# A transformer layer on eight cores: load order, where two groups are convolved, and who rounds the weights

**Trace summary.** The page is one execution under the profiler, slowest core; times in us unless marked ns, Lnnn a source line. Parts: engine busy times, 40 slices in busy tenths (PEclk is TensorE's granted clock), DMA queues, the critical chain, the costliest instruction groups (busy, mean ns, idle before and its releaser), DMA issues.

```text
span 1238.9 us, 24480 instructions; the slowest of 8 cores (1228.7 to 1238.9 us)
## 1 busy us (share of the span) xinstructions
PE 1079.7 (87%) x7802; PEld 748.6 (60%) x7802; DVE 990.3 (80%) x1774; ACT 798.0 (64%) x1273; POOL 128.3 (10%) x380
## 2 busy tenths in 40 slices
PE   0126676489999999999999999999999999999887
PEld 0114465366776766767767677676766776766433
DVE  2766457788989898888989898989898988878873
ACT  1348989867585767576767667676757585545630
POOL 0100402020202011010201020202010200000000
PEclk9998788889999999999999999999999999999999
DMA  8747824501011111121111212111101001111112
GB/s 233 261 180 235 275 103 155 216 20 51 24 65 35 69 35 69 35 69 35 64 41 35 69 35 69 35 69 35 70 34 51 23 34 35 35 35 35 68 49 71
DMA packets 23453, 97.90 MB, mean 79 GB/s; under 512 B 2848, under 2 KB 5536, under 8 KB 17952
## 3 DMA queue, kind: packets, MB, share of 16 engines
q1 hardware_dynamic: 23328, 96.35, 22.7%
HBM read 79.56 MB, written 16.78 MB: 78 GB/s over the span
## 4 chain that ended last, share of the span: by engine, by line
PE 75%; DVE 6%; ACT 6%; DMA 6%; issue 5%; SPq 1%; DVEq 0%; POOL 0%; ACTq 0%; POOLq 0%
PE psE L390 17%; PE psF L390 17%; PE psA L351 16%; PE psB L351 15%; DMA sb_raw<-w2r 3%; PE psD L376 3%; PE psC L376 2%; DMA sb_raw<-w1r 2%; ACT sb_raw L847 2%; PE psG L437 1%; SPq L243 1%; DVE sb_yv L667 1%; DVE sb_h L716 1%; PE psG L327 1%; PE psH L327 1%
## 5 line engine op out<-in xcount | busy, mean ns | idle before, releaser
L390 PE MATMUL psE<-sb_w2q,sb_h 128*128 128x512 fp8e4 x1024 | 389.0, 380 | 10.7 <-ACT sb_g L969 6.3
L390 PE MATMUL psF<-sb_w2q,sb_h 128*128 128x512 fp8e4 x1024 | 389.1, 380 | 0.0
L351 PE MATMUL psA<-sb_xqT,sb_w1q 128*128 128x256 bf16 x2048 | 256.7, 281 | 22.5 <-DVE sb_w1q L552 16.9
L351 PE MATMUL psB<-sb_xqT,sb_w1q 128*128 128x256 bf16 x2048 | 250.9, 277 | 17.6 <-DVE sb_w1q L552 10.6
L351 PEld LDWEIGHTS psA<-sb_xqT,sb_w1q 128*128 128x128 fp8e4 x2048 | 205.5, 101 | 75.9 <-issue 24.3
L351 PEld LDWEIGHTS psB<-sb_xqT,sb_w1q 128*128 128x128 fp8e4 x2048 | 202.6, 99 | 69.3 <-issue 20.2
L390 PEld LDWEIGHTS psE<-sb_w2q,sb_h 128*128 128x128 f16 x1024 | 100.3, 98 | 113.1 <-issue 16.9
L671 DVE SCALAR_TENSOR_TENSOR sb_yv<-sb_h,sb_convw,sb_yv 128x256 f32<-128x256 f16 x288 | 139.5, 485 | 31.1 <-DVE sb_yv L667 1.4
L716 DVE TENSOR_TENSOR sb_h<-sb_h,sb_rb 128x1024 int16<-128x1024 f16 x128 | 156.4, 1222 | 8.6 <-ACT sb_rb L847 3.4
L390 PEld LDWEIGHTS psF<-sb_w2q,sb_h 128*128 128x128 f16 x1024 | 100.3, 98 | 97.5 <-issue 1.2
L847 ACT ACTIVATE sb_yv<-sb_h,sb_convb,sb_convw 128x256 f32<-128x256 f16 x288 | 155.6, 589 | 0.1
(11 more groups left out here) (130 smaller groups left out, 1201.2 us busy)
## 6 DMA issues: line engine op xcount, KB each, us to landing
sb_raw<-w2r SPq DMA_DIRECT2D x26, 1024.0 KB, 6.7
sb_xin<-x SPq DMA_DIRECT2D x16, 1024.0 KB, 5.1
sb_raw<-w1r SPq DMA_DIRECT2D x16, 1024.0 KB, 17.1
sb_xres<-x SPq DMA_DIRECT2D x32, 512.0 KB, 4.2
out<-sb_g SPq DMA_DIRECT2D x32, 512.0 KB, 2.9
sb_basis_f<-basis SPq DMA_DIRECT2D x1, 512.0 KB, 8.5
sb_basisT_f<-basisT SPq DMA_DIRECT2D x1, 512.0 KB, 8.5
sb_coef_f<-qc SPq DMA_DIRECT2D x1, 128.0 KB, 3.4
```

The costliest lines, as they stand in the source:

```text
L351: mm = t.matmul(out=psAB[m % 2][:, cc * 256:(cc + 1) * 256], lhsT=w1q[:, 2 * m + cc, dk, :], rhs=xqT[p % 2][:, dk, :], start=(dk == 0), st ...
L390: mm = t.matmul(out=bank[:, 0:512], lhsT=ring[i % 3][:, c, 2 + tl * 128: 130 + tl * 128], rhs=w2q[:, c, o:o + 512], start=(c == 0), stop=( ...
```

**Timings so far.**

| what | value |
|---|---|
| time, median of 3 | 1240.92 us |
| the profiled execution's own time | 1240.4 us |
| its span on the slowest core (core 5) | 1238.9 us |
| spans of the eight cores | 1228.7 to 1238.9 us |
| busy: TensorE, VectorE, ScalarE, GpSimd | 1079.7, 990.3, 798.0, 128.3 us |
| last w1 block landed | 80.0 us |
| first up-projection matmul began | 89.0 us |
| evictions of the up-projection by 262 us | 39, so step 38 was done |
| ScalarE busy from 90 to 260 us | 155 us of 170 |
| VectorE busy from 90 to 260 us | 111 us of 170 |
| TensorE busy from 90 to 260 us | 109 us of 170 |

**Task.**

```python
# x [16, 2048, 1024]; every core has two of the 16 sequences
xn = layernorm(x)
# attention without softmax, in factored weights, with a decay between positions
s = ((scores(xn) * decay_weights) @ values(xn)) @ o_w.T * out_scale
# feed-forward: both weight matrices are rounded to -1, 0, 1, the activations to int8
scale_w = 1 / clip(mean(abs(w)), 1e-5)             # one mean over all of w1, one over all of w2
w_q     = clip(round(w * scale_w), -1, 1) / scale_w
h = quant(xn) @ w1_q.T                             # 1024 -> 4096
h = silu(depthwise_conv(h, 3 taps along the sequence) + conv_b)
y = quant(h) @ w2_q.T                              # 4096 -> 1024
out = x + s * silu(y)
```

**Patch.**

- Loads: sixteen small constant loads become two from arrays packed on the host (`wide`, 1.5 MB, and `small`, 0.4 MB), which are issued after x of the first group and the first w1 block. The preparation of the constants moves behind the normalization of the first group in the engines' order. The buffers of the w1 blocks are laid out anew, so that the waits for the constants and for the second group's normalization ahead of w1 blocks 10 and 15 fall away; only the load of x of the second group, ahead of block 6, still waits for the first group's normalization.
- Sums of w1: ScalarE takes blocks 2, 4, 7, 9, 12 and 14 and half of block 15, VectorE the rest.
- Rounding: VectorE alone does twelve of the w1 blocks and six of the w2 blocks in two passes (scale and min to int16, then max to fp8); the others keep the ScalarE pass.
- Convolution: all 16 pairs of groups 0 and 1 go to TensorE; from group 2 on the split is as before. The buffers `yv` of the VectorE convolution now lie over the diagonals that only groups 0 and 1 need.

```diff
+FULL = 2
+def on_pe(i, n):
+    return i < FULL or n in T_PAIRS
-W1_ORDER = [0, 1, 15] + list(range(2, 15))
+W1_SLOT = [0, 1, 6, 16, 7, 8, 2, 17, 3, 4, 5, 18, 9, 10, 11, 12]
+W1_ACT = [2, 4, 7, 9, 12, 14]
-W2_SLOT1 = [2, 3, 4, 5, 6, 7, 8, 2, 3, 2, 4, 5, 10, 11, 12, 13]
+W2_SLOT1 = [13, 14, 6, 7, 8, 2, 3, 4, 5, 9, 4, 5, 10, 11, 12, 13]
+W1_ALONE = [0, 2, 3, 4, 6, 7, 8, 10, 11, 12, 14, 15]
+W2_ALONE = [W2_ORDER[k] for k in (2, 4, 7, 9, 12, 14)]
...
         for j in range(16):
-            if j == 5:
+            if j == 1:
+                y.dma_start(out=wide[:, :], in_=din["wide"]).then_inc(
+                    S["const"], 16)
+                y.dma_start(out=small[:, :], in_=din["small"]).then_inc(
+                    S["const"], 16)
+            if j == 6:
                 load_x(y, 1)
-            if j == 10:
-                y.wait_ge(S["cst"], 2)
-            if j == 15:
-                y.wait_ge(S["xn"], 8)
...
         def cv(i, n):
-            if n in V_PAIRS:
+            if not on_pe(i, n):
                 return
...
         def quant_w(w, j):
+            alone = j in (W2_ALONE if w else W1_ALONE)
...
+            part = halves(raw[s][:, :].bitcast(I16))[:, :, 0:1024]
+            chain(ts(part, halves(raw[s][:, :]), col(SW2 if w else SW1), 1.0,
+                     ALU.mult, ALU.min))
+            ts(halves(dst), part, -1.0, None, ALU.max,
                saturate=False).then_inc(S["w2q" if w else "w1q"], 1)
...
         def scale_w(w, j):
+            if j in (W2_ALONE if w else W1_ALONE):
+                return
...
+        def sum_w1(j):
+            a, k = (1024, 16) if j == 15 else (0, j)
+            s.activation(out=out[:, a:2048], in_=raw[sl][:, a:2048], func=AF.Abs,
+                         accum_out=sums[:, 0, k:k + 1],
+                         saturate=False).then_inc(S["ab1"], 1)
...
                 if p == 0 and m == 8:
                     right_edge(0)
-                    gp.wait_ge(S["ws2"], 7)
+                    gp.wait_ge(S["ws2"], 5)
-                    for b in range((len(T_PAIRS) + 1) // 2):
+                    for n in range(NP):
```

More of the change, by code:

```diff
@@ L48, with pe_index, pe_pair, v_index @@
 T_PAIRS = [n for n in range(NP) if n not in V_PAIRS]
-T_CHUNKS = [2 * n + cc for n in T_PAIRS for cc in range(2)]
-W1_ORDER = [0, 1, 15] + list(range(2, 15))
+FULL = 2
+DIAG = T_PAIRS + V_PAIRS
+def pe_index(i, n):
+    if i < FULL:
+        return NP * i + n
+    return NP * FULL + len(T_PAIRS) * (i - FULL) + T_PAIRS.index(n)
+def pe_pair(q):
+    if q < NP * FULL:
+        return q // NP, q % NP
+    q -= NP * FULL
+    return FULL + q // len(T_PAIRS), T_PAIRS[q % len(T_PAIRS)]
+def v_index(i, n):
+    return len(V_PAIRS) * (i - FULL) + V_PAIRS.index(n)
+def v_pair(q):
+    return FULL + q // len(V_PAIRS), V_PAIRS[q % len(V_PAIRS)]
+def on_pe(i, n):
+    return i < FULL or n in T_PAIRS
+W1_SLOT = [0, 1, 6, 16, 7, 8, 2, 17, 3, 4, 5, 18, 9, 10, 11, 12]
+W1_ACT = [2, 4, 7, 9, 12, 14]
+N_SUM1 = 17
 W2_FIRST = [6, 7, 8, 9, 10, 11, 12, 13, 14, 15, 3, 4, 0, 1, 2, 5]
-W2_SLOT1 = [2, 3, 4, 5, 6, 7, 8, 2, 3, 2, 4, 5, 10, 11, 12, 13]
+W2_SLOT1 = [13, 14, 6, 7, 8, 2, 3, 4, 5, 9, 4, 5, 10, 11, 12, 13]
 W2_AGAIN = [6, 7, 8, 9, 10, 11, 12, 13, 14, 15]
@@ L60 @@
 W2_PASS = 10
+W1_ALONE = [0, 2, 3, 4, 6, 7, 8, 10, 11, 12, 14, 15]
+W2_ALONE = [W2_ORDER[k] for k in (2, 4, 7, 9, 12, 14)]
 def row0(i):
     return (i // GPB) * S_FULL + (GPB - 1 - i % GPB) * GT
+EYE, ONE, MSK, EXPO, QRW, CVW, CVB = [128 * i for i in range(6)] + [736]
+C_SE, C_DLG, C_OSC, N_SMALL = 768, 769, 770, 771
 def host_consts():
@@ L85, in build_nc @@
     for name, shape in [
[L86 to L92, removed]
+            ("x", [ROWS, D]), ("wide", [128, 3 * D]),
+            ("w1r", [NP, 128, 2048]), ("w2r", [NP, 128, 2048]),
+            ("small", [128, N_SMALL])]:
         din[name] = nc.dram_tensor(name, shape, F32, kind="ExternalInput").ap()
@@ L110, in sbuf @@
         return t
+    w1q_at = top
     w1q = sbuf("w1q", [128, HC, DCK, 128], F8)
@@ L116, in build_nc @@
     diag_at = top
-    diag = sbuf("diag", [128, len(T_CHUNKS) * 3, 128], F16)
-    yv = [sbuf("yv%d" % i, [128, 2, GT], F32) for i in range(NYV)]
-    top += 8192 * 3 - (top - diag_at)
+    diag = sbuf("diag", [128, HC * 3, 128], F16)
+    yv_at = diag_at + len(T_PAIRS) * 6 * 128 * 2
+    yv = [at("yv%d" % i, [128, 2, GT], F32, yv_at + 8 * GT * i)
+          for i in range(NYV)]
     w2q_at = top
@@ L129, in build_nc @@
     slot_at += [w2q_at + 8192 * s for s in range(4)]
-    slot_at += [q_at, q_at + 8192, top]
-    raw = [at("raw%d" % s, [128, 2048], F32, slot_at[s]) for s in range(16)]
+    slot_at += [q_at, q_at + 8192, None]
+    slot_at += [w1q_at + 2048 * 4, w1q_at + 2048 * 8, w1q_at + 2048 * 12]
+    raw = [None if a is None else at("raw%d" % s, [128, 2048], F32, a)
+           for s, a in enumerate(slot_at)]
     xin = sbuf("xin", [128, 2, D], F32)
@@ L137, in build_nc @@
     xqT = [sbuf("xqT%d" % i, [128, DCK, GT], BF16) for i in range(2)]
-    basis_f = at("basis_f", [128, DCK, NB], F32, xqT_at)
-    basisT_f = at("basisT_f", [128, D], F32, xqT_at + 4096)
+    wide = at("wide", [128, 3 * D], F32, xqT_at)
+    basis_f = wide[:, 0:D].rearrange("p (c n) -> p c n", c=DCK)
+    basisT_f = wide[:, D:2 * D]
+    coef_f = wide[:, 2 * D:3 * D].rearrange("p (k c n) -> p k c n", k=4, c=2)
     xnT_at = top
     xnT = sbuf("xnT", [128, DCK, GT], BF16)
-    coef_f = at("coef_f", [128, 4, 2, NB], F32, xnT_at)
     basis = sbuf("basis", [128, DCK, NB], BF16)
     basisT = sbuf("basisT", [128, D], BF16)
-    eyef = sbuf("eyef", [128, 128], F32)
+    small = sbuf("small", [128, N_SMALL], F32)
+    eyef, onem, mmat, dtmask, qrow = [
+        small[:, o:o + 128] for o in (EYE, ONE, MSK, EXPO, QRW)]
+    convw = small[:, CVW:CVW + HC * 3]
+    convb = small[:, CVB:CVB + HC]
     eye_b = sbuf("eye_b", [128, 128], BF16)
     eye_h = sbuf("eye_h", [128, 128], F16)
-    onem = sbuf("onem", [128, 128], F32)
-    dtmask = sbuf("dtmask", [128, 128], F32)
-    qrow = sbuf("qrow", [128, 128], F32)
     wi = sbuf("wi", [128, 256], BF16)
     mqk = sbuf("mqk", [128, 128], BF16)
-    convw = sbuf("convw", [128, HC * 3], F32)
-    convb = sbuf("convb", [128, HC], F32)
     cols = sbuf("cols", [128, 40], F32)
-    sums = sbuf("sums", [128, 2, 16], F32)
+    sums = sbuf("sums", [128, 2, N_SUM1], F32)
     bst = sbuf("bst", [128, 2, 2, 6], F32)
@@ L189, in build_nc @@
              "nwt", "ng", "dg", "lh", "rh", "re2"]
-    names += ["raw%d" % s for s in range(16)]
+    names += ["raw%d" % s for s in range(19)]
     S = {n: ctx.enter_context(nc.semaphore("s_" + n)) for n in names}
     def col(i, n=1):
+        if i in (SE, DLG, OSC):
+            i = {SE: C_SE, DLG: C_DLG, OSC: C_OSC}[i]
+            return small[:, i:i + n]
         return cols[:, i:i + n]
@@ L198, in rounded, with halves @@
         return raw[sl][:, 0:1024].bitcast(I16)
+    def halves(a):
+        return a.rearrange("p (a x) -> p a x", a=2)
     def bf(bank):
@@ L553, in ts, with constants @@
                                    op0=op0, op1=op1, **kw)
[L555 to L567, removed]
+        def constants():
+            v.wait_ge(S["const"], 2 * 16)
+            v.tensor_copy(out=eye_b[:, :], in_=eyef[:, :])
+            v.tensor_copy(out=eye_h[:, :], in_=eyef[:, :])
+            v.tensor_copy(out=wi[:, 128:256], in_=eyef[:, :])
+            v.tensor_copy(out=basis[:, :, :], in_=basis_f[:, :, :])
+            ts(basisT[:, :], basisT_f[:, :], col(OSC), None, ALU.mult)
+            v.wait_ge(S["pcst"], 1)
+            v.tensor_copy(out=mqk[:, :], in_=psG[:, 0:128])
+            v.tensor_copy(out=wi[:, 0:128], in_=psG[:, 128:256]).then_inc(S["cst"], 1)
+            v.wait_ge(S["amsk"], 1)
+            v.tensor_tensor(out=dtmask[:, :], in0=dtmask[:, :], in1=mmat[:, :],
+                            op=ALU.mult).then_inc(S["cst"], 1)
+            v.wait_ge(S["cst"], 2)
         def stats(e, tl):
@@ L608, in sum_w1 @@
         def sum_w1(j):
-            v.wait_ge(S["raw%d" % j], 16)
-            v.reduce_sum(out=sums[:, 0, j:j + 1], in_=raw[j][:, :], axis=AX.X,
+            sl = W1_SLOT[j]
+            n = 1024 if j == 15 else 2048
+            v.wait_ge(S["raw%d" % sl], 16)
+            v.reduce_sum(out=sums[:, 0, j:j + 1], in_=raw[sl][:, 0:n],
+                         axis=AX.X,
                          apply_absolute_value=True).then_inc(S["sum1"], 1)
@@ L624, in quant_w @@
         def quant_w(w, j):
+            alone = j in (W2_ALONE if w else W1_ALONE)
             if w == 0:
-                s = j
+                s = W1_SLOT[j]
                 dst = w1q[:, 2 * j:2 * j + 2, :, :].rearrange("p a b c -> p (a b c)")
-                v.wait_ge(S["w1s"], W1_ORDER.index(j) + 1)
+                if not alone:
+                    v.wait_ge(S["w1s"], 1 + sum(
+                        i not in W1_ALONE for i in range(j)))
+                if j in (4, 8, 12):
+                    v.wait_ge(S["w1q"], j)
             else:
```

(98 more changed lines are left out.)

108 lines of the change are left out of this document (45 added, 63 removed).

**Effect.** Run time went down by 2.6%.

| | before | after |
|---|---|---|
| median | 1241.08 us (4 runs) | 1208.9 us (4 runs, 1208.41 to 1209.13) |
| ratio, 95% interval | | 0.9739 [0.9722, 0.9756] |
| span of the slowest core | 1238.9 us (core 5) | 1207.6 us (core 4) |
| last w1 block landed | 80.0 us | 69.0 us |
| first up-projection matmul (step 0) | 89.0 us | 75.05 us |

The kernel is 32.2 us faster. The spans of the slowest cores split that into three terms: 14.0 us of an earlier step 0, 20.3 us of a shorter ramp (from step 0 to the first down-projection matmul: 177.4 us before, 157.1 us after), and 3.0 us given back once TensorE is full. The sum, 31.3 us, is the difference of the spans.

The account below looks back on a forecast made before the run. ScalarE was taken to bound the ramp and TensorE everything from about 260 us on. An 11 us earlier start plus 30 us of ramp minus 4 us gave 37 us, to 1204 us, range 1190 to 1224.

Parts of the forecast that it names:

- TensorE paces the kernel from about 260 us on: Steady part: TensorE is full (60.00 of 60 us), so what the change can win lies ahead of it.
- A loss of 4 us: Once TensorE is full: the rest of group 1's nine moved pairs costs it about 4 us.
- Step 0 begins about 11 us earlier: Start: loads without a stop land the last w1 block near 70 instead of 80 us; split sum takes 1 us off.
- ScalarE is the full engine of the ramp and is relieved; VectorE stays level: Ramp: ScalarE's busy time falls from 155 to about 108 us; VectorE's stays near 113 us, from 111.
- The eighteen first passes: Ramp: VectorE gains 18 first passes of some 1.4 us each, 26 us in all.
- 140 to 145 us for the 39 steps that took 173, thus about 30 us less: Ramp: three engines near 110 us each, coupled step by step, need 140 to 145 us, about 30 us less.
- The way to a slower end: Ramp: VectorE's two-pass blocks add 26 us, lower-clocked diagonals 20 us, ScalarE's relief wins nothing; about 1252 us, chance of slower 0.03.

**Why the prediction was right, and where a term was too large.**

The kernel went from 1241.08 to 1208.9 us, 32.2 us faster, ratio 0.9739 [0.9722, 0.9756]; 1204 us was forecast, with 1190 to 1224 us as the range. **The main cause is three gains that add up, all ahead of the point where TensorE becomes full.** Each was put back alone in the changed kernel: the convolution of groups 0 and 1 on ScalarE and VectorE again cost 13.7 us (1222.58 us), the old order of constants and loads at the start cost 11.1 us (1219.96 us), and ScalarE's scaling of all weight blocks cost 8.5 us (1217.37 us). Together that is 33.3 us, where 32.2 us were measured. The divided sum of w1 and the new buffers of the w2 loads were in all of these kernels and were not put back alone.

- **TensorE paces the kernel from about 260 us on, so only the ramp and the start matter: right.** From the first down-projection matmul to the end it took 972.5 us before and 975.5 us after. A loss of 4 us was forecast there, for the convolutions of group 1 that now run while TensorE is full, and it was 3.0 us. That these convolutions are its cause is not shown: with the convolution alone put back, the stretch took 975.4 us on the slowest core, and 972.5 to 975.5 us over the eight cores.
- **"Step 0 begins about 11 us earlier": right in its cause, too small in size; it came 14.0 us earlier.** The last w1 block landed at 69.0 instead of 80.0 us, as forecast (70). The forecast counted 21 MB at 311 to 330 GB/s as 65 to 68 us; the division gives 64 to 68 us, and 327 GB/s was measured from 3 to 69 us. Counting from the landing, the first matmul took 6.1 us instead of 9.0 us: 1.1 us came from the divided sum (1 us was forecast), 0.7 us from the first block's scaling, now 1.29 us on VectorE instead of 2.00 us on ScalarE, and 1.2 us from the way between the two, where the transposes of the scale row no longer stand. With the start put back alone the landing, the first up-projection, the first down-projection and the end all moved by 11.0 to 11.4 us: a late start passes on in full. The mechanism was the load queue: from 3 to 69 us the DMA engines were busy for 0.99 of the time in the changed kernel, for 0.89 with the start put back and for 0.85 before. The forecast did not see that the old start also parted the cores: with it put back, the later core of each pair began step 0 some 12 us later than in the changed kernel and the earlier one 7 us later, and the time is that of the slowest core.
- **ScalarE is the full engine of the ramp and is relieved; VectorE stays level: right.** The forecast took ScalarE from 155 to 108 us and VectorE from 111 to 113 us, up to step 38; in the like stretch after (76 to 227 us) they were busy for 113.3 and 113.5 us. The eighteen first passes took 24.0 us, 1.33 us each, where 1.4 us was worked out.
- **"140 to 145 us for the 39 steps that took 173, thus about 30 us less": this is the mis-sized term.** The 39 steps took 171.4 us before and 152.1 us after, 19.3 us less; the whole ramp went from 177.4 to 157.1 us, 20.3 us less. VectorE's work was right, and ScalarE's 5 us too low; what was put too low above all is the time in which the busiest engine stands idle, 38 us of the like stretch, where the forecast left 27 to 32 us on top of 113. That three engines with almost equal work in a fixed order wait for each other more than one full engine with two slack ones fits these numbers and was not tested by itself.
- **What the forecast did not see is GpSimd, and the loads of w2.** GpSimd builds 16 pairs of diagonals instead of 7, in 27.8 instead of 12.0 us, next to VectorE's new passes, and the two slow each other. With two of the three Newton steps (for the inverse deviation, ahead of the diagonals) left out, so that the diagonals began 8.6 us earlier, the kernel became 3.4 us slower (1212.29 us). With half of the diagonals moved behind the first left edges (copies of edge columns for the convolution), it became 6.2 us slower (1215.09 us); the last two of them took 4.4 us ahead of the next group's Newton steps. But GpSimd alone does not hold the ramp: TensorE stood idle for it for 3.1 us in all of the ramp, and ScalarE for 4.3 us. For loads of w2, ScalarE stood idle for 17.2 us in the ramp, where it was 6.8 us before, and behind two of these waits TensorE stood idle for ScalarE's copies of the normalized x for 12.5 us, hardly less than before (14.0 us). The first time it was the last sum of w2, which stands ahead of the copies in ScalarE's order and waited 3.7 us for its load. In all six kernels with one thing changed back or left out this wait was there, 3.9 to 5.2 us long, also in the one whose diagonals were done by 130.4 us. Leaving out a quarter of the columns of most w2 loads changed nothing (1208.86 us), and neither did it take this wait away (5.2 us, with the DMA engines 0.92 busy from 119 to 146 us in both kernels). How much of the 10 us by which the ramp fell short of the forecast lies with GpSimd, with this load and with the waits between equally loaded engines was not separated and stays open.
- **The way to a slower end did not come.** It had VectorE's two-pass blocks ahead of its evictions stretch phase 0 (the first sixteen steps) by 26 us, and a lower clock make the added diagonals dear. The seventeenth eviction was done 70.4 us after step 0 before, and 65.8 us after it now. The granted clock in the ramp did not fall; it went from 0.84 to 0.90 on the average, with TensorE busy for 0.72 of the ramp instead of 0.65.

**What to carry to other kernels.**

Where one engine is full in a ramp and the others are not, moving its work pays, but only as far as the next engine; expect the idle time of the busiest engine to grow once the loads are level (here from 20 to 39 us), and cost that growth from the chain, not from the sum of busy times. Put back each part alone: here a part that looks like housekeeping, the order of the constants and of the first normalization, was worth 11 us because the load queue waited for it. When an engine newly appears in the chain of waits, ask how long the other engines really stood idle for it before shortening it: GpSimd filled 40 us of this chain, TensorE stood idle for it for 3.1 us, and shortening its work won nothing. And when work is moved to VectorE, look at what GpSimd does in the same microseconds.

**What the runs showed of the hardware.**

VectorE and GpSimd slow each other's instructions. GpSimd's operations on 128x2 elements have a median of 0.195 us on one of their lines; next to VectorE's two-pass blocks some took 1.2 to 1.3 us, about the length of one of VectorE's passes. Two of them in the chain of the changed kernel, with a short one between:

```profile
110.45 1.20 POOL sb_cols L1137
111.78 0.21 POOL sb_cols L1139
...
112.14 1.30 POOL sb_cols L1141
```

It goes the other way too. VectorE's groups from 119 to 147 us in the changed kernel, while GpSimd builds diagonals:

```profile
L587 DVE TENSOR_SCALAR sb_w1q<-sb_raw 128x2048 fp8e4<-128x2048 int16 x2 | 4.6, 2304 | 0.2
L589 DVE TENSOR_SCALAR sb_raw<-sb_raw,sb_cols 128x2048 int16<-128x2048 f32 x2 | 3.5, 1758 | 0.0
L709 DVE TENSOR_TENSOR sb_h<-psB,sb_scolb 128x512 f16<-128x512 f32 x4 | 2.7, 685 | 3.2 <-PE psB L385 3.2
```

The passes from SBUF to SBUF went from 1.23 to 2.30 us and from 1.28 to 1.76 us; the eviction from PSUM stayed at 0.685 us. Of GpSimd's sixteen pairs of diagonals the five that began while such a pass was running took 2.45 us and the other eleven 1.46 to 1.47 us, also those beside VectorE's two reductions of 1024 elements, which kept their 1.21 us. The Trainium skill, "SBUF — State Buffer", section "SBUF: two separate sides", says that VectorE in a two-port mode and GpSimd take a shared pair of ports as an exclusive lock for a whole instruction, so that the other one waits; the trace agrees, by these numbers, though it does not show the mode in which a pass ran.

A load that brought 1536 instead of 2048 columns kept the DMA engines as busy: in the kernel with a quarter of the columns of most w2 loads left out, they were busy for 0.92 of the stretch from 119 to 146 us at 238 GB/s, against 0.92 at 307 GB/s in the changed kernel. The page of the profile counts 20028 packets in both kernels, for 92.92 and 97.90 MB.

The cores of a neighbouring pair did not keep step before the change: in the profiled execution one of each pair ended 7.7 to 8.2 us before the other. After the change the two ended within 4.2 us of each other.
